# Keeping the node features of every second step in SBUF instead of those of the first 26 steps

## The chip, the cores and the metric

The kernel runs on one core of one Trainium2 chip. The metric is the device time of one execution in microseconds; the figure given for a kernel is the median of its runs. The engines are called as the profile calls them: PE (matrix products), PEld (its weight loads), DVE (vector), ACT (scalar), POOL (GpSimd) and SP (the sync engine, which here only issues DMAs).

## The reference, cut to what matters

A graph has 50,000 nodes with 128 features each (float32) and 25,000 edges, sorted by their target. Four layers run one after the other over the same edges:

```
h = x
for i in (0, 1):  h = relu(conv(h, i))
h = conv(h, 2)
   where conv(h, i) = segment_sum(h[src] * weight, dst) @ W_rel[i] + b_rel[i] + h @ W_root[i]
x = layernorm(x + h)
m = x[src] @ W[g] + b[g], with g = edge_type // 10        # one of three weight matrices by edge
x = layernorm(x + relu(segment_sum(m, dst) / max(in_degree, 1)))
```

So a layer gathers source rows of the whole table, sums them by target, and adds a product of the node's own features. The first three layers are numbered 0 to 2 here and in the code (`l`), the typed one 3 (`LAYERS`).

## The kernel before, in words

**Tiling.** The nodes are padded to 49 steps (`STEPS`) of 1,024; a step is two groups of 512 nodes, so a layer has 98 groups. The edges are 49 groups of 512. One step of a layer handles one step of nodes and, some steps ahead (`lead`, 4 or 5), one group of edges.

**Data paths.** POOL gathers source rows by indirect DMA (L645, four per edge group). The gathered or transformed edge rows are written to a table in DRAM (`plain_rows` in layers 1 and 2, `edge_rows` in layers 0 and 3) by DMAs that ACT issues (`write_edges`, L1395 and L1399). SP reads, for every node group, a packed word with its place in that table (L537) and issues three window loads from it (four in layer 3; L545 and L548), into a ring of four groups; a group's loads wait until PE has finished the group four before (L536). DVE builds the 0/1 or weighted placement matrices (`place`), and PE adds up `root_w` x own features (L1251) and windows x placement (L1260) in one PSUM bank. ACT takes the bank out (`features`, L1402): `next_t` (L1416) holds the features in transposed form, from which PE makes node rows (L1283, L1285); DVE copies the rows and ACT stores them to `h` in DRAM, where the next layer gathers them. In layers 2 and 3 DVE adds the residual and computes layernorm statistics, and ACT applies them (L1470).

**A node's own features between layers.** They are needed in transposed form by L1251 of the next layer. For the first 26 steps (`RES_STEPS`) ACT takes the bank out a second time into the SBUF tile `kept` (L1411). For the last 23 steps `next_t` is written to a DRAM table `spill` by a 512 KB DMA (`spill_step`, L1424) in layers 0 and 1, and read back in layers 1 and 2 into `feat_t`, which has room for two steps (`load_features`, L1433), one step before its use. In layer 0 `feat_t` is loaded from the input for all steps. In layer 2 the normalised rows of the first 26 steps go into `kept` too (L1467), and in layer 3 they are the residual (L1040); for the last 23 steps the residual is loaded from DRAM in 512 KB pieces (`load_residual`, L1444), one step ahead.

**Order of the work.** Each engine runs its own written-out program; semaphores are its only links. `walk` (L206) gives the order of steps: two steps written out, a loop of 6 bodies of 4 steps (the kept ones), two steps written out, a loop of 3 bodies (not kept), and the last steps written out. In its program for step m ACT first takes out the last group of step m-1, then issues the store of the rows of step m-2, the loads for step m+1, and the spill of step m-1 (all before the second group), and then the edge write. All of ACT's DMAs are in one queue, SP's in a second, POOL's in a third. `next_t` has room for two steps: before a group is written to it, ACT waits until the spill of the step two before has landed (L1415). At the start of a layer SP and ACT wait for all spills of the layer before, and POOL and SP for all stores of rows.

The functions that the diff touches, and what calls them, with the line numbers that the profile uses:

Of the kernel before, what the change touches and what calls it, by code (L numbers as in the profile page):

```python
# [21 lines left out]
F32 = mybir.dt.float32  # L22
# [35 lines left out]
RES_BODIES = 6  # L58
RES_STEPS = DRAIN + RES_BODIES * BODY
LOOPED = (STEPS - GATHER_LEAD) // BODY  # L60
RES_GROUPS = 2 * RES_STEPS
# [7 lines left out]
class At:  # L69
# [3 lines left out]
    def __init__(self, i, c, per, looped=False):  # L73
        self.i, self.c, self.per, self.looped = i, c, per, looped
        self.n = i * per + c

    def plus(self, k):
        return At(self.i, self.c + k, self.per, self.looped)
# [55 lines left out]
def step_of(g):  # L134

    return At(g.i, g.c // 2, g.per // 2, g.looped)


def spills(layers, slot):

    return min(layers, LAYERS - 1) * count(slot, 2, STEPS, RES_STEPS)


def spills_before(l, m):

    if l == LAYERS - 1 or m.kept:
        return 1 + spills(l, m.slot(2))
    return spills(l, m.slot(2)) + m.uses(2, STEPS, 0) - count(m.slot(2), 2, RES_STEPS)


def feat_uses(l, m):

    if l == 0:
        return m.uses(2, STEPS, 0)
    slot = m.slot(2)
    return (count(slot, 2, STEPS) + (l - 1) * count(slot, 2, STEPS, RES_STEPS)
            + m.uses(2, STEPS, 0) - count(slot, 2, RES_STEPS))


def resid_uses(l, m):  # L160

    if l < LAYERS:
        return m.uses(4, STEPS, 0)
    return count(m.slot(4), 4, STEPS) + m.uses(4, STEPS, 0) - count(m.slot(4), 4, RES_STEPS)
# [36 lines left out]
def first_group(m):  # L201

    return At(m.i, 2 * m.c, 2 * m.per, m.looped)


def walk(engine, step):  # L206
# [17 lines left out]
def gnn_kernel(nc, x, x_t, src, dst, dst_sorted, dst_lanes, dst_rows, dst_runs, etype, weight, w_rel, b_rel, w_root, w_typed, b_typed, out):  # L224
# [9 lines left out]
    spill = nc.dram_tensor("spill", (STEPS, D, 2 * GD), F32, kind="Internal").ap()  # L234
# [4 lines left out]
    with ExitStack() as ctx:  # L239
# [46 lines left out]
        kept = sb("kept", [P, RES_GROUPS * GD])  # L286
# [164 lines left out]
        s_spill = [sem(f"s_spill{b}") for b in range(2)]  # L451
# [25 lines left out]
        def _(sp):  # L477
# [55 lines left out]
            def fast():  # L533
# [29 lines left out]
                for l in range(LAYERS + 1):  # L563
# [25 lines left out]
        def _(pool):  # L589
# [30 lines left out]
            for ring in (*s_edge_st, *s_store, *s_spill):  # L620
# [108 lines left out]
        def _(dve):  # L729
# [175 lines left out]
            def fast():  # L905
# [123 lines left out]
                def residual(g):  # L1029
# [9 lines left out]
                    if g.kept:  # L1039
                        other = kept[:, bass.ds(GD * g.n, GD)].rearrange("p (j d) -> p j d", j=NG)  # L1040
# [116 lines left out]
        def _(pe):  # L1157
# [37 lines left out]
            def fast():  # L1195
# [38 lines left out]
                def nodes(l, g):  # L1234
# [9 lines left out]
                    if l < LAYERS:  # L1244
                        if l == 0 or not g.kept:

                            pe.wait_ge(s_feat[g.slot(4) // 2], 16 * feat_uses(l, step_of(g)))
                            feats_g = feat_t[:, g.slot(4) // 2, GD * (g.c % 2):GD * (g.c % 2 + 1)]
                        else:
                            feats_g = kept[:, bass.ds(GD * g.n, GD)]  # L1250
# [85 lines left out]
        def _(act):  # L1336
# [17 lines left out]
            def fast():  # L1354
# [47 lines left out]
                def features(l, g):  # L1402
# [7 lines left out]
                    if l < LAYERS - 1 and g.kept:  # L1410
                        act.activation(kept[:, bass.ds(GD * g.n, GD)], ps_node[b][:, :], func,  # L1411
# [3 lines left out]
                    act.wait_ge(s_spill[m.slot(2)], 16 * spills_before(l, m))  # L1415
# [3 lines left out]
                def spill_step(l, m):  # L1419

                    if l >= LAYERS - 1 or m.outside(STEPS) or m.kept:
                        return
                    act.wait_ge(s_next, nth(l * NGP + 2 * m.n + 1))
                    act.dma_start(spill[bass.ds(m.n, 1)].squeeze(0),  # L1424
                                  next_t[:, 2 * m.slot(2):2 * m.slot(2) + 2, :].rearrange("p g n -> p (g n)")
                                  ).then_inc(s_spill[m.slot(2)], 16)

                def load_features(l, m):
# [3 lines left out]
                    of = spill if l else x_t  # L1432
# [160 lines left out]
```

## Time and profile before

| | |
|---|---|
| runs | 1463.16, 1467.18 and 1479.16 us; median 1467.18 us |
| profiled execution | span 1471.9 us; no other time of it is given |
| busy | PE 1205.8 us (82%), DVE 997.2 (68%), POOL 835.0 (57%), ACT 727.9 (49%) |
| DMA | 403.04 MB in 293060 packets, mean 274 GB/s |
| ACT's queue of DMAs (q10) | 266.66 MB, 48.9% of the 16 engines' span |
| SP's queue (q1) | 83.67 MB, 21.4% |
| POOL's gathers (q0) | 51.78 MB, 12.9% |
| 512 KB spills and their loads | 46 and 46 |
| 512 KB residual loads of layer 3 | 23 |

All four layers run in one span, and they have different limits, so a mean over the span says little. Layer 0 does its steps from about 63 to 386 us, layer 1 from 416 to 713, layer 2 from 742 to 1062 and layer 3 from 1112 to 1466; between them the engines wait until rows are stored and first edges gathered. In each layer step 26 is the border between kept and spilled: about 237, 555, 897 and 1300 us. The DMA share counts how busy the 16 DMA engines were, 1.00 being all of them all the time.

### The profile page before, as it was taken

How to read it: one execution, taken by the hardware profiler on the slowest of the kernel's cores; microseconds unless marked ns; L12 is line 12 of the kernel's file. 1: busy time of each engine (PE TensorE's matmuls, PEld its weight loads, DVE VectorE, ACT ScalarE, POOL GpSimd, SP SyncE). 2: the span in 40 equal slices, each digit the busy share in tenths (PEclk: the TensorE clock that was granted, in tenths of full speed). 3: DMA queues.
4: the chain of work that ended last, by engine and by line, in shares of the span. 5: the costliest groups of instructions: out<-in, count | busy, mean ns of one | idle time of the engine just before them, and what ended most of it. 6: DMA issues, size and time to landing. Idle time of an engine off the chain costs nothing.

```text
span 1471.9 us, 36271 instructions
## 1 busy us (share of the span) xinstructions
PE 1205.8 (82%) x6476; PEld 866.7 (59%) x6476; DVE 997.2 (68%) x3908; ACT 727.9 (49%) x1674; POOL 835.0 (57%) x1153
## 2 busy tenths in 40 slices
PE   0799999999579997788478786777659999989984
PEld 0688888777458876566355554555425555545554
DVE  3566665555646554444369997787817999989997
ACT  0244443222134442122048886776824777767776
POOL 5776666551277776551377665553067666656620
PEclk9999999999889999999789999889979999999995
DMA  2699999999668889999679998999726676679985
GB/s 71 176 317 301 304 301 319 359 351 352 211 200 274 275 261 312 349 370 365 225 239 337 335 327 310 363 349 363 246 81 171 215 216 210 211 242 290 289 277 189
DMA packets 293060, 403.04 MB, mean 274 GB/s; under 512 B 43478, under 2 KB 202839, under 8 KB 292970
## 3 DMA queue, kind: packets, MB, share of 16 engines
q10 hardware_dynamic: 87120, 266.66, 48.9%
q1 hardware_dynamic: 180538, 83.67, 21.4%
q0 software_dynamic: 25312, 51.78, 12.9%
q14 instruction: 66, 0.54, 0.1%
q8 instruction: 24, 0.39, 0.1%
HBM read 222.77 MB, written 179.16 MB: 273 GB/s over the span
## 4 chain that ended last, share of the span: by engine, by line
PE 22%; DMA 18%; issue 17%; DVE 13%; SPq 12%; ACT 5%; POOL 5%; ACTq 3%; DVEq 1%; POOLq 0%
SPq L545 7%; PE ps_node L1260 6%; PE ps_node L1251 6%; DMA feat_t<-spill 5%; DVE ln_stats L998 5%; POOL gather_ring L645 5%; PE ps_pair L1283 4%; SPq L537 3%; DMA win<-edge_rows 3%; DMA win<-plain_rows 3%; DVE ps_pair L966 3%; ACT kept L1470 3%; ACT rows L1470 2%; DVE ln_mv L1009 2%; PE ps_pair L1219 2%
## 5 line engine op out<-in xcount | busy, mean ns | idle before, releaser
L645 POOL DMA_INDIRECT gather_ring<-h,src_ring x588 | 569.2, 968 | 254.7 <-issue 146.9
L1260 PEld LDWEIGHTS ps_node<-place,win 128*128 128x128 f32 x1764 | 290.0, 197 | 231.9 <-issue 181.8
L1260 PE MATMUL ps_node<-place,win 128*128 128x171 f32 (+1 forms) x1764 | 320.5, 318 | 68.2 <-DMA win<-plain_rows 62.3
L1416 ACT ACTIVATE next_t<-ps_node,rel_bt 128x512 f32<-128x512 f32 x294 | 200.0, 680 | 256.1 <-PE ps_node L1260 219.7
L940 DVE TENSOR_SCALAR place<-iota_row,window_node,window_weight 128x171 f32<-128x171 f32 (+1 forms) x882 | 281.4, 375 | 0.4
L979 DVE COPY rows<-ps_pair 128x512 f32<-128x512 f32 x196 | 135.4, 691 | 190.5 <-PE ps_pair L1283 187.8
L1251 PE MATMUL ps_node<-feat_t,root_w 128*128 128x512 f32 x380 | 207.2, 628 | 53.0 <-DMA feat_t<-spill 50.2
L1470 ACT ACTIVATE rows<-resid,ln_shift,ln_rstd 128x128 f32<-128x128 f32 x576 | 235.8, 481 | 22.6 <-issue 22.5
L645 POOL DMA_INDIRECT gather_ring<-in_x,src_ring x196 | 187.9, 959 | 70.8 <-issue 56.1
L1283 PE MATMUL ps_pair<-rel_w,next_t 128*128 128x128 f32 x1568 | 207.1, 275 | 1.8 <-ACT next_t L1416 1.6
L1283 PEld LDWEIGHTS ps_pair<-rel_w,next_t 128*128 128x128 f32 x1568 | 196.7, 191 | 3.0 <-ACT next_t L1416 2.0
L1228 PE MATMUL ps_pair<-typed_w,edge_t 128*128 128x384 f32 x392 | 171.8, 520 | 0.0
L998 DVE BATCH_NORM_STATS2 ln_stats<-resid 128x6 f32<-128x128 f32 x784 | 169.2, 278 | 0.1
L1411 ACT ACTIVATE kept<-ps_node,rel_bt 128x512 f32 (+1 forms) x104 | 71.5, 687 | 194.6 <-PE ps_node L1260 146.2
L1264 PE MATMUL ps_node<-win,place 112*128 112x128 f32 x784 | 121.5, 302 | 32.1 <-DVE place L931 31.9
L1264 PEld LDWEIGHTS ps_node<-win,place 112*128 112x128 f32 x784 | 102.3, 204 | 53.3 <-DVE place L931 29.1
L632 POOL COPY src_ring<-src_tab 128x4 int32 (+1 forms) x196 | 38.6, 197 | 160.4 <-DMA h<-rows 139.9
L1453 ACT ACTIVATE ln_std<-ln_mv,eps_col 128x4 f32<-128x4 f32 x196 | 57.7, 294 | 118.9 <-DVE ln_mv L1009 102.0
L966 DVE COPY_PREDICATED ps_pair<-taken,ps_pair 128x256 f32<-128x256 int32 x196 | 83.3, 425 | 45.9 <-PE ps_pair L1230 37.1
L985 DVE TENSOR_TENSOR resid<-ps_pair,resid 128x512 f32<-128x512 f32 x98 | 67.3, 686 | 64.5 <-PE ps_pair L1285 61.8
L1251 PE MATMUL ps_node<-kept,root_w 128*128 (+1 forms) x208 | 109.2, 607 | 0.8 <-issue 0.8
L1368 ACT ACTIVATE edge_t<-ps_edge_t 128x512 f32<-128x512 f32 x98 | 58.4, 596 | 78.9 <-PE ps_edge_t L1205 44.8
(113 smaller groups left out, 1140.3 us busy)
## 6 DMA issues: line engine op xcount, KB each, us to landing
h<-rows ACTq DMA_DIRECT2D x121, 512.0 KB
win<-plain_rows SPq DMA_DIRECT2D x588, 64.0 KB
edge_rows<-edge_out ACTq DMA_DIRECT2D x98, 264.0 KB
feat_t<-in_x_t ACTq DMA_DIRECT2D x49, 512.0 KB
plain_rows<-gather_ring ACTq DMA_DIRECT2D x98, 256.0 KB
resid<-in_x ACTq DMA_DIRECT2D x49, 512.0 KB
out_x<-rows ACTq DMA_DIRECT2D x49, 512.0 KB
spill<-next_t ACTq DMA_DIRECT2D x46, 512.0 KB
```

The costliest lines, as they stand in the source:

```text
L645: pool.indirect_dma_start(out=gather_ring[:, k.slot(4), j, 0:D], out_offset=None, in_=h_tabs[l][:, :], in_offset=bass.IndirectOffsetOnAxis ...
L940: op = dve.tensor_scalar(place[:, at, lo:hi], iota_row[:, 0:hi - lo], window_node[:, col], window_weight[:, col], ALU.is_equal, ALU.mult)
L966: dve.copy_predicated(typed_rows(h, 0), mask, typed_rows(h, t)).then_inc(s_second if t == 1 else s_third, 1)
L979: dve.tensor_copy(rows[:, m_slot, half, :], ps_rows[g.slot(2)][:, :].rearrange("p (j d) -> p j d", j=NG)).then_inc(s_rows, 1)
L998: op = dve.bn_stats(ln_stats[:, b, j, :], pre[:, step_of(g).slot(4), NG * g.slot(2) + j, :])
L1228: pe.matmul(bank, edge_t[:, k.slot(2), j * P:(j + 1) * P], typed_w[:, :, :].rearrange("p a b -> p (a b)"), start=True, stop=False)
L1251: pe.matmul(bank[:, :], root_w[:, l, :], feats_g, start=True, stop=False)
L1260: op = pe.matmul(bank[:, lo:hi], rows_j[:, 0:D], place_j, start=False, stop=(j == kind.count - 1))
L1264: op = pe.matmul(bank[:, j * D:(j + 1) * D], place_j, rows_j[:, 0:D], start=True, stop=True)
L1283: op = pe.matmul(to, of, rel_w[:, l + 1, :], start=True, stop=True)
L1416: act.activation(next_t[:, g.slot(4), :], ps_node[b][:, :], func, bias=rel_bt[:, l:l + 1]).then_inc(s_next, 1)
L1470: op = act.activation(to, pre[:, m.slot(4), NG * g.slot(2) + j, :], ACT.Identity, bias=ln_shift[:, b, j:j + 1], scale=ln_rstd[:, b, j:j + 1])
```

## The change

`kept` now holds the even steps (25 of 49, `KEPT_STEPS`), and the odd ones (24, `SPILLED`) go through `spill`. Which of the two a step is follows from its place in the loop body, so `walk` needs one loop of 10 bodies (`LOOPED`) where it had two loops and two written-out steps between them. From layer 1 on, features are loaded from `spill` three steps ahead of their use (`m.plus(3)`), into the two halves of `feat_t` in turn, the first one at the start of the layer. The spills share one semaphore, and ACT waits for it only before it writes `next_t` for an odd step. In layer 2, ACT waits for free `rows` only in odd steps. SP no longer waits for the spills at the start of a layer; ACT still does, and at the start of layer 3 ACT now waits for all stores of rows too. The diff, cut:

```diff
-RES_BODIES = 6
-RES_STEPS = DRAIN + RES_BODIES * BODY
 LOOPED = (STEPS - GATHER_LEAD) // BODY
-RES_GROUPS = 2 * RES_STEPS
+KEPT_STEPS = len(range(0, STEPS, 2))
+SPILLED = len(range(1, STEPS, 2))
+KEPT_GROUPS = 2 * KEPT_STEPS
...
     @property
     def kept(self):
-        return self.n * BODY < RES_STEPS * self.per if isinstance(self.n, int) else self.looped
+        return (self.c * BODY // self.per) % 2 == 0
+    @property
+    def pair_c(self):
+        return self.c * BODY // self.per // 2
+    @property
+    def pair_n(self):
+        return self.i * (BODY // 2) + self.pair_c
+    @property
+    def kept_group(self):
+        return 2 * self.pair_n + (self.c % 2 if self.per == 2 * BODY else 0)
...
 def spills_before(l, m):
-    if l == LAYERS - 1 or m.kept:
-        return 1 + spills(l, m.slot(2))
-    return spills(l, m.slot(2)) + m.uses(2, STEPS, 0) - count(m.slot(2), 2, RES_STEPS)
+    return 1 + spills(l) + (m.pair_n if l < LAYERS - 1 else 0)
+def feat_slot(l, m):
+    return m.pair_c % 2 if l else m.slot(2)
...
     for m in range(DRAIN):
         step(At(0, m, BODY))
-    with engine.Fori(0, RES_BODIES) as i:
+    with engine.Fori(0, LOOPED) as i:
         for c in range(BODY):
-            step(At(i, DRAIN + c, BODY, True))
-    for m in range(RES_STEPS, RES_STEPS + DRAIN):
-        step(At(RES_BODIES, m - RES_BODIES * BODY, BODY))
-    behind = RES_STEPS + DRAIN - (RES_BODIES + 1) * BODY
-    with engine.Fori(RES_BODIES + 1, LOOPED) as i:
-        for c in range(BODY):
-            step(At(i, behind + c, BODY))
-    for m in range(LOOPED * BODY + behind, STEPS + DRAIN):
+            step(At(i, DRAIN + c, BODY))
+    for m in range(DRAIN + LOOPED * BODY, STEPS + DRAIN):
         step(At(m // BODY, m % BODY, BODY))
...
                         for b in range(2):
                             sp.wait_ge(s_store[b], 16 * (1 + stores(l, b)))
-                            sp.wait_ge(s_spill[b], 16 * (1 + spills(l, b)))
...
                     m = step_of(g)
-                    act.wait_ge(s_spill[m.slot(2)], 16 * spills_before(l, m))
+                    if not m.kept:
+                        act.wait_ge(s_spill, 16 * spills_before(l, m))
                     act.activation(next_t[:, g.slot(4), :], ps_node[b][:, :], func,
...
-                    of = spill if l else x_t
-                    act.dma_start(feat_t[:, m.slot(2), :], of[bass.ds(m.n, 1)].squeeze(0)
-                                 ).then_inc(s_feat[m.slot(2)], 16)
+                    of = spill[bass.ds(m.pair_n, 1)] if l else x_t[bass.ds(m.n, 1)]
+                    at = feat_slot(l, m)
+                    act.dma_start(feat_t[:, at, :], of.squeeze(0)).then_inc(s_feat[at], 16)
...
-                    act.wait_ge(s_store[m.slot(2)], 16 * m.uses(2, STEPS, l))
+                    if l == LAYERS or not g.kept:
+                        act.wait_ge(s_store[m.slot(2)], 16 * m.uses(2, STEPS, l))
...
-                        for b in range(2):
-                            act.wait_ge(s_spill[b], 16 * (1 + spills(l, b)))
-                    load_features(l, At(0, 0, BODY))
+                        act.wait_ge(s_spill, 16 * (1 + spills(l)))
+                        if l == LAYERS:
+                            for b in range(2):
+                                act.wait_ge(s_store[b], 16 * (1 + stores(l, b)))
+                    load_features(l, At(0, 1 if l else 0, BODY))
...
                             if not b:
-                                if l and isinstance(m.n, int) and m.n == RES_STEPS:
-                                    load_features(l, m)
-                                load_features(l, m.plus(1))
-                                if l == LAYERS and isinstance(m.n, int) and m.n == RES_STEPS:
-                                    load_residual(l, m)
+                                load_features(l, m.plus(3 if l else 1))
                                 if not (l < LAYERS and isinstance(m.n, int) and m.n == 0):
                                     load_residual(l, m.plus(1))
```

## Rows read from the trace of the kernel before

**Rows 1.** Stretches: window, length, five engines' busy us (count), PEclk, DMA share, GB/s.
```profile
63.00:237.00 174.00, 173.74 (x1159) 148.09 (x1158) 109.32 (x343) 81.92 (x133) 117.98 (x170) 1.00 0.95 304
237.00:386.00 149.00, 141.82 (x907) 116.68 (x907) 85.36 (x277) 38.90 (x61) 60.14 (x86) 1.00 1.00 344
416.00:555.00 139.00, 136.12 (x804) 108.40 (x804) 79.03 (x200) 64.23 (x102) 109.47 (x137) 0.99 0.82 263
555.00:713.00 158.00, 130.25 (x741) 100.13 (x740) 71.05 (x183) 32.19 (x47) 69.55 (x87) 0.98 0.99 346
742.00:897.00 155.00, 123.45 (x610) 84.80 (x609) 140.26 (x699) 121.05 (x293) 112.77 (x142) 0.98 0.97 319
897.00:1062.00 165.00, 123.44 (x552) 87.43 (x552) 128.75 (x647) 114.08 (x279) 65.83 (x82) 0.89 0.94 329
1112.00:1300.00 188.00, 176.16 (x841) 99.30 (x842) 174.36 (x705) 131.21 (x371) 125.78 (x189) 1.00 0.68 205
1300.00:1466.00 166.00, 140.75 (x645) 84.12 (x643) 150.65 (x650) 119.39 (x333) 66.95 (x103) 0.89 0.83 265
390.00:430.00 40.00, 16.12 (x74) 12.31 (x73) 21.16 (x55) 6.11 (x10) 29.32 (x37) 0.66 0.47 145
```

**Rows 2.** L1416, one per node group: ns min/median/max, first and last start, six stretches.
```profile
L1416 ACT ACTIVATE next_t<-ps_node,rel_bt x54: 678/678/688, 63.0 to 236.5; 128x512 f32<-128x512 f32 x54
...
L1416 ACT ACTIVATE next_t<-ps_node,rel_bt x45: 682/688/690, 236.5 to 386.8; 128x512 f32<-128x512 f32 x45
...
L1416 ACT ACTIVATE next_t<-ps_node,rel_bt x51: 679/680/698, 416.5 to 553.6; 128x512 f32<-128x512 f32 x51
...
L1416 ACT ACTIVATE next_t<-ps_node,rel_bt x46: 680/687/688, 556.3 to 710.6; 128x512 f32<-128x512 f32 x46
...
L1416 ACT ACTIVATE next_t<-ps_node,rel_bt x51: 665/668/688, 742.0 to 894.3; 128x512 f32<-128x512 f32 x51
...
L1416 ACT ACTIVATE next_t<-ps_node,rel_bt x47: 663/668/688, 897.4 to 1061.3; 128x512 f32<-128x512 f32 x47
```

**Rows 3.** The chain of waits in order of time: start us, us, what.
```profile
545.66 3.38 DMA win<-plain_rows
...
556.21 6.40 DMA feat_t<-spill
...
669.29 9.96 DMA win<-plain_rows
...
897.36 6.83 DMA feat_t<-spill
...
1300.16 6.60 DMA resid<-h
```

**Rows 4.** Who waited for whom: total us, times, longest; 555 to 713, then 897 to 1062.
```profile
PE ps_node L1251 <- DMA feat_t<-spill: 15.8, 14, 6.2
...
PE ps_node L1251 <- DMA feat_t<-spill: 34.4, 17, 8.5
```

**Rows 5.** DMA queues: packets, MB, share of the 16 engines' span.
```profile
q10 hardware_dynamic: 87120, 266.66, 48.9%
```

**Rows 6.** The chain of waits by line, 440 to 540 us only.
```profile
by line: SPq L545 54.4%; issue 27.6%; SPq L537 15.3%; SPq L536 1.4%; SPq L211 0.7%; SPq L558 0.4%; SPq L559 0.3%
```

**Rows 7.** SP's word load L537: 442 to 550, 576 to 700, 776 to 893 us.
```profile
L537 SPq TENSOR_LOAD <-words x39: 266/272/1058, 444.2 to 549.4; - x39
...
L537 SPq TENSOR_LOAD <-words x37: 267/764/1449, 575.4 to 696.5; - x37
...
L537 SPq TENSOR_LOAD <-words x40: 265/273/1818, 776.6 to 890.7; - x40
```

**Rows 8.** L1044, the residual of layer 3, by group.
```profile
L1044 DVE SCALAR_TENSOR_TENSOR resid<-ps_node,kept x52: 659/692/693, 1114.0 to 1300.1; 128x512 f32<-128x512 f32 x52
...
L1044 DVE SCALAR_TENSOR_TENSOR resid<-ps_node,resid x46: 656/686/692, 1306.9 to 1460.9; 128x512 f32<-128x512 f32 x46
```

More of the change, by code:

```diff
@@ L69, with __init__ @@
 class At:
-    def __init__(self, i, c, per, looped=False):
-        self.i, self.c, self.per, self.looped = i, c, per, looped
+    def __init__(self, i, c, per):
+        self.i, self.c, self.per = i, c, per
         self.n = i * per + c
     def plus(self, k):
-        return At(self.i, self.c + k, self.per, self.looped)
+        return At(self.i, self.c + k, self.per)
     def slot(self, ring):
@@ L134, in step_of, with spills @@
 def step_of(g):
-    return At(g.i, g.c // 2, g.per // 2, g.looped)
-def spills(layers, slot):
-    return min(layers, LAYERS - 1) * count(slot, 2, STEPS, RES_STEPS)
+    return At(g.i, g.c // 2, g.per // 2)
+def spills(layers):
+    return min(layers, LAYERS - 1) * SPILLED
 def spills_before(l, m):
-    if l == LAYERS - 1 or m.kept:
-        return 1 + spills(l, m.slot(2))
-    return spills(l, m.slot(2)) + m.uses(2, STEPS, 0) - count(m.slot(2), 2, RES_STEPS)
+    return 1 + spills(l) + (m.pair_n if l < LAYERS - 1 else 0)
+def feat_slot(l, m):
+    return m.pair_c % 2 if l else m.slot(2)
 def feat_uses(l, m):
@@ L201, in first_group @@
 def first_group(m):
-    return At(m.i, 2 * m.c, 2 * m.per, m.looped)
+    return At(m.i, 2 * m.c, 2 * m.per)
 def walk(engine, step):
@@ L284, in gnn_kernel @@
         words = sb("words", [1, 2 * NGP], I32)
-        kept = sb("kept", [P, RES_GROUPS * GD])
+        kept = sb("kept", [P, KEPT_GROUPS * GD])
         src_ring = sb("src_ring", [P, 4, NG], I32)
@@ L450, in gnn_kernel @@
         s_next = sem("s_next")
-        s_spill = [sem(f"s_spill{b}") for b in range(2)]
+        s_spill = sem("s_spill")
         s_back = sem("s_back")
@@ L619, in _ @@
                 pool.sem_inc(ring, CREDIT)
-            for ring in (*s_edge_st, *s_store, *s_spill):
+            for ring in (*s_edge_st, *s_store, s_spill):
                 pool.sem_inc(ring, 16)
@@ L1039, in residual @@
                     if g.kept:
-                        other = kept[:, bass.ds(GD * g.n, GD)].rearrange("p (j d) -> p j d", j=NG)
+                        other = kept[:, bass.ds(GD * g.kept_group, GD)].rearrange("p (j d) -> p j d", j=NG)
                     else:
@@ L1245, in nodes @@
                         if l == 0 or not g.kept:
-                            pe.wait_ge(s_feat[g.slot(4) // 2], 16 * feat_uses(l, step_of(g)))
-                            feats_g = feat_t[:, g.slot(4) // 2, GD * (g.c % 2):GD * (g.c % 2 + 1)]
+                            at = feat_slot(l, step_of(g))
+                            pe.wait_ge(s_feat[at], 16 * feat_uses(l, step_of(g)))
+                            feats_g = feat_t[:, at, GD * (g.c % 2):GD * (g.c % 2 + 1)]
                         else:
-                            feats_g = kept[:, bass.ds(GD * g.n, GD)]
+                            feats_g = kept[:, bass.ds(GD * g.kept_group, GD)]
                         pe.matmul(bank[:, :], root_w[:, l, :], feats_g, start=True, stop=False)
@@ L1423, in spill_step @@
                     act.wait_ge(s_next, nth(l * NGP + 2 * m.n + 1))
-                    act.dma_start(spill[bass.ds(m.n, 1)].squeeze(0),
+                    act.dma_start(spill[bass.ds(m.pair_n, 1)].squeeze(0),
                                   next_t[:, 2 * m.slot(2):2 * m.slot(2) + 2, :].rearrange("p g n -> p (g n)")
-                                  ).then_inc(s_spill[m.slot(2)], 16)
+                                  ).then_inc(s_spill, 16)
                 def load_features(l, m):
@@ L1479, in store @@
                     if l == LAYERS - 1 and m.kept:
-                        of = kept[:, bass.ds(2 * GD * m.n, 2 * GD)].rearrange("p (j d) -> p j d", j=2 * NG)
+                        of = kept[:, bass.ds(GD * m.kept_group, 2 * GD)].rearrange("p (j d) -> p j d", j=2 * NG)
                     else:
```

15 lines of the change are left out of this document (6 added, 9 removed).

## The prediction

> **What bounds the kernel now.** First I cut the span at the layer borders and at step 26, because no mean over the span speaks of a stage. [rows 1] has one line for each half of each layer. Read the PE column against the length, and then the DMA share. Layer 0's kept half keeps PE busy for 173.7 of 174 us at a DMA share of 0.95; its spilled half has 141.8 of 149 at 1.00. Layer 1's kept half has 136.1 of 139 at only 0.82; its spilled half falls to 130.3 of 158, at 0.99. Layer 2 has a DMA share of 0.97 and 0.94, and a DVE that is busy 140.3 of 155 us in the kept half. Layer 3 is below 0.9 in both halves. So the kernel alternates between a bound by PE (kept halves of layers 0 and 1) and one by the DMA engines (spilled halves), and layer 1 has unused DMA time in one half and too little in the other.
>
> Then the pace: [rows 2] has first and last start of the one instruction that ACT does for each group. Two groups are a step, so a step takes (236.5 - 63.0) / 53 x 2 = 6.55 us in layer 0 kept, 6.83 spilled; 5.48 in layer 1 kept, 6.86 spilled; 6.09 in layer 2 kept, 7.13 spilled.
>
> Then the chain of waits at the borders [rows 3]: at 556.21, 897.36 and 1300.16 a load of a spilled step or of a residual is issued when it is already needed, and 6.40, 6.83 and 6.60 us of the chain pass in it. Without these, the spilled pace is (154.3 - 6.4) / 45 x 2 = 6.57 in layer 1 and (163.9 - 6.8) / 46 x 2 = 6.83 in layer 2. After the border the loads one step ahead still come late: PE waited for them 15.8 us in layer 1 and 34.4 us in layer 2 in all, the border included [rows 4].
>
> A second limit lies close behind. In layer 1's kept half the chain is SP's own queue, 54% the window loads and 15% the word load [rows 6]: SP is as slow as PE there.
>
> **The change, part by part.**
>
> *More transfers.* 48 spills and loads instead of 46 and 46, and 24 residual loads instead of 23: one spill more in layers 0 and 1 each, one load more in layers 1 and 2 each, one residual in layer 3. ACT's queue moved 266.66 MB in 48.9% of 1471.9 us [rows 5], 2.70 us per MB, so 512 KB (0.524 MB) cost 1.42 us of the DMA engines. That is 2.8 us of DMA time in layer 1, 1.4 in layers 0, 2 and 3, before anything hides it.
>
> *Layer 0.* DMA work is 0.95 x 174 + 1.00 x 149 = 314 us of the 323; with one spill more 315.7, a mean share of 0.977. PE's floor is the kept pace, 49 x 6.55 = 321. Both limits stand within 2% of the 323 us that it takes now. The ends are -2 us (PE alone) and +6 (a share no better than the kept half's 0.95: 315.7 / 0.95 = 332, less what the last steps without gathers give back). I take +1: the spilled half shows that 1.00 is held for 149 us.
>
> *Layer 1.* DMA work is 0.82 x 139 + 0.99 x 158 = 270.4 us of 297. Two transfers are added, and two loads (of steps 1 and 3) go out at the layer's start, where the share is 0.47 (the last line of [rows 1]) and nothing is hidden behind them: net 270.4. A mean share of 0.97 would need 279 us, a gain of 18; PE's floor of 49 x 5.48 = 269 is below that. SP stands against it. Its word load takes 272 ns in the kept half and 764 in the spilled one (medians) [rows 7], with SP never ahead. Half of the groups with 0.5 us more are 49 x 0.5 = 24 us on top of the floor of 269, so 293 and a gain of 4. Which end? In layer 2's kept half, at a share of 0.97, the load is at 273 again [rows 7], so busy DMA engines alone don't stretch it. I take 14, nearer to the DMA end.
>
> *Layer 2.* Work 0.97 x 155 + 0.94 x 165 = 305.5 us of 320; one load more, and two loads moved into the start: 304. At a share of 0.985 that is 309, a gain of 11. The lower end is the border wait alone less one slower step, 6.8 - 0.7 = 6. DVE's floor (140.3 us in 25.5 steps, 5.5 us a step) binds in the last steps, where gathers have ended. I take 7.
>
> *Layer 3.* Neither half is DMA-bound, and a kept and a loaded residual cost DVE the same (692 and 686 ns) [rows 8]. Only the border goes: 6.8 us from the last kept to the first loaded group, where 186.1 / 51 = 3.65 is the usual distance: 3. The first load is now issued one step and a half before its use, behind nothing.
>
> *Waits.* ACT's wait for a spill before `next_t` (odd steps only) keeps its distance of two steps. What stands behind it on ACT is the whole rest of the step: store, loads, the next groups' outputs; PE waits for `next_t` one group later. A spill goes out after the features of its second group and must have landed three groups later: 1.5 steps less some 0.9 us of ACT's issues, so 7.7 us at 5.75 us a step. No row gives a spill's landing; the same size on the same queue took 6.40 to 6.83 us [rows 3], the slowest transfer there 9.96. At the first the wait costs nothing; at the second the period of two steps can't be under 9.96 + 0.9 + 2.7 = 13.5 us, 6.8 a step, which would put layer 1 at 333 us and the kernel 36 us above its present time in that layer. I take 0, by the row of equal size. SP's dropped wait and ACT's new one for stores are worth 0: at the layer's start the gathers wait for the same stores, and windows wait for the gathers. One loop less is worth under 1 us: it stands in no row.
>
> *Sum.* -1 + 14 + 7 + 3 = 23 us. Against the profiled execution: 1471.9 - 23 = 1449. Its span is 4.7 us above the median of the runs, so the forecast is 1467.2 - 23 = 1444.
>
> **A rule beside the rows.** The highest rate that [rows 1] shows is 346 GB/s at a share of 0.99, and I used the share as the ceiling. The Trainium skill, in "Perfetto Trace Analysis", section "Engine Utilization", calls about 120% of 358 GB/s (430) the practical ceiling of a core that runs alone. By it the DMA engines would bind nowhere here, and the rival "all kept" below would be the forecast; the trace disagrees, since its engines are fully busy at 346.
>
> **Rivals.**
>
> *All kept (10%).* The spilled halves are slow because loads come late, not because DMA time is short; three steps of lead then bring every step to the kept pace. For it: the waits of [rows 4]. Against it: 0.99 and 1.00 in [rows 1]. Layer 0 gains 23 x 0.28 = 6, layer 1 23 x 1.09 + 6.4 = 31, layer 2 23 x 0.74 + 6.8 = 24, layer 3 three: 64, so 1403.
>
> *Steps keep their own pace (28%).* Odd steps take the spilled pace, even ones the kept; nothing evens out within two steps, since the rings are that short. Only the borders go, 6.4 + 6.8 + 3, less one spilled step for a kept one in three layers, 1.1 + 0.7 + 0.3: 14, so 1453.
>
> *Windows (7%), slower.* With spills in every part of a layer, SP's windows land late everywhere. At 545.66, before the border, one took 3.38 us, at 669.29 9.96 [rows 3]. Its place is the ring of four groups: at layer 1's kept pace SP has 4 x 2.74 = 11.0 us from the release of a slot to its use, and some 2.8 of that go to the word and three issues (SP's pace in that half). Above a landing of 8 us it decides, and all steps run at the spilled pace: layer 0 +7, layer 1 26 x 1.09 - 6.4 = +22, layer 2 26 x 0.74 - 6.8 = +12, layer 3 -3: +38, so 1505. The Trainium skill, in "DMA: Bandwidth & Descriptors", section "Queues, rings and completion order", says that a transfer's semaphore write lands only after every earlier write from the same DMA engine, across its queues, which speaks for this rival; no row here separates the two.
>
> *The spill wait (5%)*, with the ends above: from no gain in layer 1 upward, so 1458 or more.
>
> **How the numbers follow.** The forecast has 50%; its own range is the sum of the ends: 2 + 18 + 11 + 3 = 34 gained to -6 + 4 + 6 + 3 = 7, 1433 to 1460. For eight in ten the range goes to 1425 below, part of the way to all kept, and to 1465 above, past steps that keep their own pace; left out are windows and most of the two 10% and 5% cases. One per cent (14.7 us, to 1452.5) is about what a measurement tells from no change. Faster: 0.88 of the forecast's 50, all 10, a third of the 28: 63. Slower: the 7 and a little of the 5: 9. Within: 28.
>
> **What would show it.** The waits of 6.4, 6.8 and 6.6 us at the borders are gone and PE no longer waits for `feat_t<-spill`. The rows of L1416 have one pace over a whole layer, about 5.7 to 5.9 us a step in layer 1, 6.4 to 6.6 in layer 2, 6.6 to 6.7 in layer 0, and the DMA share of layer 1 is 0.95 or more from 430 us on. Wrong would be: layer 1 above 6.1 a step (then look whether SP's word load stays at 0.7 us, ACT waits for spills, or PE for windows), layer 0 above 6.8, or a share well under 0.95 at an uneven pace.

## The result, and the profile after

The changed kernel takes 1495.70 us (median of 4 runs, 1490.09 to 1503.12), beside 1473.17 for the kernel before (4 runs, 1463.16 to 1493.11). The ratio is 1.0135, with a 95% interval of 1.0087 to 1.0184: slower, with the whole interval above 1, where 1444 us and a gain of 1.6% were forecast. The profiled execution took 1503.12 us, with a span of 1501.2; it is the longest of the four, which matters below.

The same stretches of the profile after, by layer (window, length, five engines' busy us, PEclk, DMA share, GB/s; they answer to the pairs of lines of [rows 1]):

```profile
63.00:402.00 339.00, 323.73 (x2078) 266.17 (x2076) 194.24 (x621) 121.37 (x192) 177.56 (x255) 1.00 0.94 311
432.00:743.00 311.00, 269.41 (x1545) 211.17 (x1544) 150.01 (x381) 95.26 (x148) 178.41 (x222) 0.97 0.89 296
772.00:1080.00 308.00, 238.52 (x1156) 165.40 (x1156) 268.45 (x1342) 235.22 (x570) 179.06 (x223) 0.96 0.99 336
```

Layers 0 and 1 have a lower DMA share than before, and yet take longer: nothing is full there any more, neither PE (323.7 of 339 us, 269.4 of 311) nor the DMA engines (0.94 and 0.89). Layer 2 is as forecast, at 0.99 throughout.

The pace, by the first and last `next_t` of each layer (L1426 is L1416 of before, [rows 2]):

```profile
L1426 ACT ACTIVATE next_t<-ps_node,rel_bt x98: 679/682/691, 63.3 to 401.9; 128x512 f32<-128x512 f32 x98
...
L1426 ACT ACTIVATE next_t<-ps_node,rel_bt x98: 679/682/688, 432.3 to 742.9; 128x512 f32<-128x512 f32 x98
...
L1426 ACT ACTIVATE next_t<-ps_node,rel_bt x98: 662/669/688, 772.3 to 1080.0; 128x512 f32<-128x512 f32 x98
```

That is 338.6, 310.6 and 307.7 us, where the kernel before took 323.8, 296.8 and 319.4. The stretch from the last of these to the first node product of layer 3 grew from 51.5 to 67.6 us, and layer 3 fell from 346.7 to 341.2. The balance: +14.8, +13.8, -11.7, +16.1, -5.5, and +1.7 for the other stretches, 29.2 of the 29.3 us between the two spans.

The waits that the change was to take away are gone. From the page after, on PE's product of the spilled features (busy us, mean ns | idle before it <- what ended most of it):

```profile
L1260 PE MATMUL ps_node<-feat_t,root_w 128*128 128x512 f32 x388 | 206.2, 614 | 9.9 <-DMA feat_t<-in_x_t 9.7
```

No load from `spill` is waited for any more, where 15.8 and 34.4 us were [rows 4]. What is late next? SP's own waits between 63 and 390 us, in layer 0 (total us, times, longest), of the kernel before:

```profile
SPq L537 <- PE ps_node L1260: 38.2, 57, 1.7
...
SPq L559 <- DMA edge_rows<-edge_out: 7.4, 11, 1.6
```

and of the changed kernel:

```profile
SPq L568 <- DMA edge_rows<-edge_out: 32.3, 23, 3.0
SPq L546 <- PE ps_node L1269: 15.1, 23, 1.1
```

SP used to wait mostly for PE, which only means that it was ahead. Now it waits for ACT's edge writes to land (23 times, about once in two steps; 21 of these writes had been issued 1.9 to 2.5 us behind a spill), and its windows go out late for that. The chain of waits between 100 and 350 us of the changed kernel, by line, begins accordingly:

```profile
by line: DMA win<-edge_rows 37.5%; DMA feat_t<-in_x_t 13.5%; PE ps_node L1269 11.3%; PE ps_node L1260 8.5%; SPq L557 8.5%; PE ps_pair L1292 6.4%; issue 6.1%; SPq L546 3.5%; PE ps_pair L1227 3.2%; PE ps_edge_t L1213 1.6%; DVE place L948 1.5%
```

And this is what ACT issues in one even and one odd step of layer 0 (timeline: start, us, what):

```profile
288.04 0.35 ACTq L1494 DMA_DIRECT2D h<-rows  x1
288.56 0.40 ACTq L1444 DMA_DIRECT2D feat_t<-in_x_t  x1
289.20 0.60 ACTq L1434 DMA_DIRECT2D spill<-next_t  x1
...
291.34 0.37 ACTq L1408 DMA_DIRECT2D edge_rows<-edge_out  x1
...
293.30 0.34 ACTq L1494 DMA_DIRECT2D h<-rows  x1
...
293.80 0.39 ACTq L1444 DMA_DIRECT2D feat_t<-in_x_t  x1
...
299.17 0.34 ACTq L1408 DMA_DIRECT2D edge_rows<-edge_out  x1
```

In the even step three transfers of 512 KB go out within 1.2 us, and the edge write, which SP waits for, 2.1 us behind the last of them in the same queue. By the semaphores that the writes raise, the edge writes of layer 0 landed 6.9 us after their issue in even steps and 3.9 us in odd ones (medians). The order is not new: in the spilled half of the kernel before, every step has it. But there the edge write stood 4.2 us behind the spill and landed after 5.1 us (medians), and SP waited 6.4 us in 149 for it.

### The profile page after: what moved, and what is told of

Its sections match the earlier page's. It is cut to its first block, busy times and chain, and to the rows that moved or that the text cites. A ratio compares the mean times of both kernels' runs of the same rounds, so it can differ in the third digit from the quotient of the medians.

```text
span 1501.2 us, 36681 instructions
## 1 busy us (share of the span) xinstructions
PE 1221.3 (81%) x6476; PEld 865.3 (58%) x6476; DVE 996.0 (66%) x3908; ACT 727.9 (48%) x1670; POOL 825.1 (55%) x1153
## 3 DMA queue, kind: packets, MB, share of 16 engines
q0 software_dynamic: 25312, 51.78, 12.8%
## 4 chain that ended last, share of the span: by engine, by line
DMA 25%; issue 17%; PE 16%; SPq 15%; DVE 15%; POOL 3%; ACT 3%; ACTq 2%; DVEq 2%; POOLq 0%
SPq L554 8%; DMA win<-edge_rows 8%; DMA win<-plain_rows 7%; DVE ln_stats L1006 5%; PE ps_node L1269 5%; DMA plain_rows<-gather_ring 5%; SPq L546 4%; PE ps_node L1260 3%; DMA feat_t<-in_x_t 3%; POOL gather_ring L653 3%; DVE ps_pair L974 3%; SPq L557 3%; PE ps_pair L1292 3%; PE ps_pair L1236 2%; DVE ln_mv L1017 2%
## 5 line engine op out<-in xcount | busy, mean ns | idle before, releaser
L1269 PEld LDWEIGHTS ps_node<-place,win 128*128 128x128 f32 x1764 | 284.0, 195 | 301.6 <-issue 190.6
L1426 ACT ACTIVATE next_t<-ps_node,rel_bt 128x512 f32<-128x512 f32 x294 | 199.8, 680 | 260.4 <-PE ps_node L1269 196.9
L1481 ACT ACTIVATE rows<-resid,ln_shift,ln_rstd 128x128 f32<-128x128 f32 x584 | 239.3, 481 | 10.5 <-issue 10.2
L653 POOL DMA_INDIRECT gather_ring<-in_x,src_ring x196 | 187.6, 957 | 66.5 <-issue 52.8
L1292 PE MATMUL ps_pair<-rel_w,next_t 128*128 128x128 f32 x1568 | 210.5, 278 | 5.8 <-ACT next_t L1426 5.8
L1292 PEld LDWEIGHTS ps_pair<-rel_w,next_t 128*128 128x128 f32 x1568 | 200.1, 194 | 7.2 <-ACT next_t L1426 7.2
L1236 PE MATMUL ps_pair<-typed_w,edge_t 128*128 128x384 f32 x392 | 182.4, 549 | 0.0
L1273 PE MATMUL ps_node<-win,place 112*128 112x128 f32 x784 | 120.4, 300 | 29.3 <-DVE place L939 29.1
L920 DVE COPY window_weight<-win 128x3 f32 (+1 forms) x98 | 18.8, 192 | 133.9 <-DMA win<-edge_rows 133.9
L1260 PE MATMUL ps_node<-kept,root_w 128*128 (+1 forms) x200 | 104.4, 604 | 0.8 <-issue 0.8
```

Of the source, the lines that this page charges most:

```text
L653: pool.indirect_dma_start(out=gather_ring[:, k.slot(4), j, 0:D], out_offset=None, in_=h_tabs[l][:, :], in_offset=bass.IndirectOffsetOnAxis ...
L1236: pe.matmul(bank, edge_t[:, k.slot(2), j * P:(j + 1) * P], typed_w[:, :, :].rearrange("p a b -> p (a b)"), start=True, stop=False)
L1260: pe.matmul(bank[:, :], root_w[:, l, :], feats_g, start=True, stop=False)
L1269: op = pe.matmul(bank[:, lo:hi], rows_j[:, 0:D], place_j, start=False, stop=(j == kind.count - 1))
L1273: op = pe.matmul(bank[:, j * D:(j + 1) * D], place_j, rows_j[:, 0:D], start=True, stop=True)
L1292: op = pe.matmul(to, of, rel_w[:, l + 1, :], start=True, stop=True)
```

## The experiments

Three theories were set against each other. A, bursts: store, load and spill stand together in the even step, and what the windows need queues behind them. B, the spill wait: ACT waits for spills before `next_t`, which shows in layer 1 of the changed kernel and in no other layer (total us, times, longest):

```profile
ACT next_t L1426 <- DMA spill<-next_t: 28.6, 11, 4.1
```

C, bytes: any spill traffic in every part of a layer makes windows late. The parts of every kernel, from the first and last `next_t` (layer 3: node product) in its one profiled execution, in us, and the ratio of its time to the kernel before timed beside it:

| kernel | layer 0 | 1 | 2 | 2 to 3 | 3 | ratio, 95% interval |
|---|---|---|---|---|---|---|
| before | 323.8 | 296.8 | 319.4 | 51.5 | 346.7 | 1 |
| e8, before again | 326.1 | 301.7 | 313.9 | 52.5 | 344.4 | one run |
| changed | 338.6 | 310.7 | 307.7 | 67.6 | 341.2 | 1.0135 (1.0087 to 1.0184) |
| e1, half spills | 325.8 | 295.3 | 311.6 | 63.6 | 342.7 | 0.9900 (0.9863 to 0.9937) |
| e2, lead of two | 334.2 | 298.6 | 305.5 | 53.6 | 341.0 | 0.9952 (0.9910 to 0.9993) |
| e3, longer next_t | 330.6 | 314.0 | 308.8 | 63.6 | 343.5 | 1.0025 (0.9992 to 1.0058) |
| e4, no spill in layer 1 | 341.6 | 278.7 | 303.3 | 67.6 | 342.2 | one run |
| e5, before + border loads | 327.2 | 293.8 | 304.4 | 63.3 | 347.2 | 0.9883 (0.9820 to 0.9946) |
| e6, e1 + e2 | 323.6 | 295.4 | 307.2 | 63.5 | 346.7 | 0.9876 (0.9827 to 0.9924) |
| e7, filler | 338.6 | 309.3 | 310.7 | 52.8 | 341.4 | 1.0078 (1.0036 to 1.0121) |
| e9, e3 + spill last | 316.6 | 294.5 | 304.1 | 63.7 | 346.0 | 0.9815 (0.9747 to 0.9882) |
| e10, e5 + filler | 326.6 | 296.7 | 310.1 | 55.0 | 346.7 | 0.9891 (0.9831 to 0.9952) |
| e11, e6 + filler | 321.2 | 292.9 | 309.8 | 59.7 | 346.2 | 0.9803 (0.9753 to 0.9854) |
| e12, e9 + e2 + filler | 321.6 | 295.0 | 317.9 | 55.4 | 343.7 | 0.9826 (0.9781 to 0.9870) |

e8 says how far one profile can be trusted: the parts of the kernel before repeat within 2.3, 4.9, 5.5, 1.0 and 2.3 us. In layer 0 there is a wider measure: the changed kernel, e2, e4 and e7 have the same code there, and took 334.2 to 341.6 us. (The expectations of e1 to e4 give the layers 2 to 3 us shorter than the table, in all kernels alike.)

**e1_half_spills.** Each spill in two halves.

```diff
-                    act.wait_ge(s_next, nth(l * NGP + 2 * m.n + 1))
-                    act.dma_start(spill[bass.ds(m.pair_n, 1)].squeeze(0), next_t[...two groups...]).then_inc(s_spill, 16)
+                    act.wait_ge(s_next, nth(l * NGP + 2 * m.n + half))
+                    act.dma_start(spill[bass.ds(m.pair_n, 1), :, GD * half:GD * half + GD].squeeze(0),
+                                  next_t[:, 2 * m.slot(2) + half, :]).then_inc(s_spill, 16)
...
                                     write_edges(l, m.plus(lead(l)))
+                                spill_step(l, m, 0)
...
-                                spill_step(l, m.plus(-1))
+                                spill_step(l, m.plus(-1), 1)
```

> The changed kernel with each 512 KB spill sent as two of 256 KB, the first half a step earlier (odd step, after the edge write), the second where the whole one was. Layers are measured by the rows of next_t, first to last: 336 us in layer 0, 308 in layer 1, 305 in layer 2 in the changed kernel, 321, 294 and 317 before. Theory A (bursts: store, load and spill stand in the same, even step, windows queue behind them, and in odd steps the DMA engines have nothing to make up with): layer 0 falls to about 325 to 328, layer 1 to about 295, layer 2 stays at 305. Theory B (ACT's wait for the spill): layer 1 falls by the 29 us or less that ACT waits there, layer 0 stays at 336. Theory C (the spill's bytes themselves, in every part of a layer, make windows late): both within 3 us of 336 and 308.

Layer 0 fell by 12.8 us and layer 1 by 15.4, with the same bytes: C is out. In layer 1 ACT still waited 21.0 us for spills, against 28.6, so that wait can account for half of the 15 us at the most.

**e2_lead_two.** Loads two steps ahead, in the odd step.

```diff
-                                load_features(l, m.plus(3 if l else 1))
+                                load_features(l, m.plus(2 if l else 1))
```

> The changed kernel with the spilled features loaded two steps ahead instead of three, which puts the load in odd steps and leaves the spill in even ones; the landing (7 us) still has more than a step to spare. Only layers 1 and 2 can change. Theory A (bursts): layer 1 falls from 308 to about 295, layer 2 by a few us below 305. Theory B (spill wait) : layer 1 falls too, but only as far as ACT's wait on the spill (29 us in all) shrinks in the trace. Theory C (bytes): both within 3 us.

Layer 1 fell by 12.1 us. The 4 us in layer 0, where the edit does nothing, are scatter. Here ACT's wait for spills falls from 28.6 to 6.2 us in the whole kernel, so this run alone would fit B as well as A.

**e3_next_ring.** Room for two spills in flight.

```diff
-        next_t = sb("next_t", [P, 4, GD])
+        next_t = sb("next_t", [P, 6, GD])
+def next_slot(g):
+    m = step_of(g)
+    return g.c % 2 if m.kept else 2 + 2 * (m.pair_c % 2) + g.c % 2
...
-        s_spill = sem("s_spill")
+        s_spill = [sem(f"s_spill{b}") for b in range(2)]
```

> The changed kernel with next_t two groups longer, so that odd steps alternate between two places and a spill may take four steps to land instead of two; nothing else moves. Theory B (spill wait): ACT's 29 us of waiting in layer 1 go, and layer 1 falls from 308 to 285 to 295; layer 0, where no such wait shows, stays at 336. Theory A and C: the wait goes, but windows are late as before, so layer 1 falls by 5 us at the most and layer 0 stays.

ACT no longer waits for spills at all, and layer 1 took 314.0 us, not less than 310.7. B falls: taking the wait away gives nothing back. Layer 0 took 8.0 us less than the changed kernel, which no theory said; 3.6 of it lie below the lowest of the four profiles with the changed kernel's layer 0, and that stays unexplained.

**e4_no_spill_l1.** Layer 2 loads what layer 0 spilled, so its values are others.

```diff
-    return min(layers, LAYERS - 1) * SPILLED
+    return min(layers, 1) * SPILLED
...
-                    if l >= LAYERS - 1 or m.outside(STEPS) or m.kept:
+                    if l >= 1 or m.outside(STEPS) or m.kept:
```

> The changed kernel without the 24 spills of layer 1 (layer 2 loads what layer 0 spilled, so it computes on other data of the same size); all loads stay. It prices the spill writes in layer 1: 24 x 1.42 = 34 us of DMA time. Theory C (bytes) and A (bursts) both: layer 1 falls from 308 to about 270, PE's pace of 5.48 us a step. Theory B: the same through the wait that is gone. If layer 1 stays above 290, the loads or something else is what is slow. Layers 0 and 2 stay at 336 and 305.

Layer 1 took 278.7 us, 32 less than the changed kernel, for 24 x 1.42 = 34 us of DMA time. Without the writes, the loads three steps ahead cost little; beside the writes their place is worth 12.1 us (e2). This run takes the bytes, the burst and nearly all of ACT's wait away together, so it prices the writes and doesn't choose between the theories.

**e5_border_loads.** The kernel before, with only the border's loads moved.

```diff
                     load_features(l, At(0, 0, BODY))
+                    for c in range(2 if l else 0):
+                        load_features(l, At(RES_BODIES, RES_STEPS - RES_BODIES * BODY + c, BODY))
...
-                                if l and isinstance(m.n, int) and m.n == RES_STEPS:
-                                    load_features(l, m)
-                                load_features(l, m.plus(1))
+                                if not (l and isinstance(m.n, int) and m.n == RES_STEPS):
+                                    load_features(l, m.plus(1))
```

> The kernel before (first 26 steps kept) with one thing done: the features of steps 26 and 27 are loaded at the start of layers 1 and 2, when feat_t is free, instead of at the border. If the border waits were the cost of the kernel before: layer 1 falls from 297 to 290 and layer 2 from 319 to 313 (rows of next_t), 13 us in all. If the DMA work that was put off at the border is only done later (the engines are full behind it): under 5 us in all.

Against the two profiles of the kernel before, layer 1 is 3 and 8 us shorter and layer 2 is 10 and 15, and the ratio is 0.9883. PE still waits 39.1 us for loads from `spill`, where it waited 50.2, but never longer than 3.5 us. The border waits were real time, and two loads placed earlier recover as much of layers 1 and 2 as all the rest together does in e6.

**e6_half_lead2.** The edits of e1 and e2 together, which make the steps more even.

> The changed kernel with both evenings together: spills in two halves and loads two steps ahead. Alone they gave 326, 295 and 312 us, and 334, 299 and 306 us, for layers 0, 1 and 2 (changed kernel 339, 311 and 308). Theory A (bursts): layer 0 at 326, layer 1 at 285 to 290 (every step has the same 768 KB and 256 KB), layer 2 at 306: some 12 us better than either alone, a ratio of 0.985 to 0.99 to the kernel before. If each evening does no more than shorten ACT's wait for a spill: layer 1 at 295 again, ratio 0.99 to 0.995.

Layer 0 came out as said (323.6), layer 1 at 295.4: no sum of the two gains, so theory A's 285 to 290 was missed, and it is the other theory's figure, although e3 had spoken against that one. The ratio, 0.9876, lies in A's range. Evening out further brings nothing once layer 1 is at 295; why not, no run shows.

**e7_filler.** Work for PE while it waits for the first edges of layer 3.

```diff
+                    for _ in range(14 if l == LAYERS else 0):
+                        pe.matmul(ps_node[0][:, :], root_w[:, 0, :], feat_t[:, 0, 0:GD], start=True, stop=True)
                     edges_here = not passes_edges(l)
```

> The changed kernel with 14 added products of 128x512 on PE between layers 2 and 3, into a bank that nobody reads, while PE waits for the first gathered edges. From the last next_t of layer 2 to the first node product of layer 3 it is 51.5 us in the kernel before, 67.6 in the changed one, 63.6, 53.6, 63.6 and 67.6 in the four others. If the difference is only the granted clock of PE in the edge work there: the clock stays at 1.0 through it and the stretch is 50 us or less. If it is gathers, stores or the new wait of ACT: 64 to 68 us again. Layers 0 to 2 stay at 339, 311 and 308.

The stretch fell to 52.8 us, not to 50 or less, and nothing else moved by more than 3 us. The changed kernel between layers 2 and 3 (columns as above):

```profile
1088.00:1100.00 12.00, 1.09 (x4) 0.71 (x4) 0.00 (x0) 0.60 (x1) 6.79 (x11) 0.50 0.22 72
1100.00:1110.00 10.00, 6.62 (x13) 2.54 (x13) 0.86 (x2) 1.05 (x3) 8.06 (x14) 0.50 0.21 53
1110.00:1120.00 10.00, 10.00 (x19) 3.64 (x18) 1.72 (x4) 2.02 (x6) 7.93 (x14) 0.50 0.25 73
...
1130.00:1140.00 10.00, 10.00 (x21) 4.09 (x20) 2.48 (x6) 2.13 (x7) 5.17 (x9) 0.50 0.46 120
```

and with the added products:

```profile
1091.00:1101.00 10.00, 7.60 (x21) 3.19 (x19) 0.00 (x0) 0.60 (x1) 6.87 (x11) 1.00 0.13 35
1101.00:1111.00 10.00, 6.73 (x17) 2.78 (x18) 0.86 (x2) 1.22 (x3) 7.99 (x14) 0.66 0.19 51
1111.00:1121.00 10.00, 10.00 (x37) 4.25 (x37) 3.66 (x9) 3.70 (x10) 8.01 (x14) 1.00 0.33 103
```

In the third line of each PE is listed as busy all the time (10.00 us of 10), and it does 37 products at a granted clock of 1.00 where it does 19 at 0.50, 2.4 against 1.2 GHz. The clock was not at 1.00 throughout (0.66 from 1101 to 1111 us), but with the added products 14.8 of the 16.1 us are gone, and ACT's new wait and the transfers are still there. So the longer stretch of this profile is the clock. The times don't show it: the two kernels have overlapping intervals (1.0036 to 1.0121 and 1.0087 to 1.0184).

**e8_before_again.** The kernel before, profiled a second time.

> The kernel before, unchanged, for a second profile. How far do its parts repeat? Layers 0 to 3 were 324, 297, 319 and 347 us. If the stretch between layers 2 and 3 (51.5 us) depends on when the clock is granted and not on the change, it may come out anywhere from 51 to 68 here too; the layers should repeat within 4 us.

The stretch came out at 52.5, next to the first profile's 51.5. Two profiles don't show that it is always so short in this kernel: e8's time, 1474.25 us, is below all but two of the runs of the same kernel timed beside it (1471.04 to 1493.06 us, the longer ones mostly with a lower mean granted clock). Nor does the stretch go with the layout of the features: e5, with the layout of before, took 63.3 us, and e2, with the changed one, 53.6. Over all kernels it ranges from 51.5 to 67.6. What decides it, no run shows.

**e9_ring_spill_last.** e3, with the spill behind the edge write.

```diff
                                 if l < LAYERS:
                                     write_edges(l, m.plus(lead(l)))
+                                spill_step(l, m.plus(-1))
...
                             if not b:
-                                spill_step(l, m.plus(-1))
```

> The longer next_t of e3_next_ring (so that the spill wait can't bind), and the whole 512 KB spill is issued half a step later, behind the edge write of the same step instead of ahead of it. Bytes, burst and queue are the same; only the order on ACT's queue changes. In layer 0, SP waited for edge writes to land 7 us in the kernel before, 32 in the changed one, 22 with the longer next_t, and layer 0 took 324, 339 and 331 us. If the edge write's place behind the burst is what makes windows late: SP's wait in layer 0 falls to 10 us or less, layer 0 to 323 to 327, and layer 1 from 314 to under 305. If it is the number of bytes in the even step, whatever their order: layer 0 stays at 331 to 339 and layer 1 at 311 to 314.

This is the pair that says most. SP's waits in layer 0 of e3:

```profile
SPq L574 <- DMA edge_rows<-edge_out: 21.6, 17, 2.5
SPq L552 <- PE ps_node L1275: 16.8, 32, 1.1
```

and of e9:

```profile
SPq L552 <- PE ps_node L1275: 26.6, 54, 1.0
...
SPq L574 <- DMA edge_rows<-edge_out: 2.6, 6, 0.8
```

The chain between 100 and 350 us in e9 is PE's own work again, 24.3%, 24.0% and 23.5% in its first three lines:

```profile
by line: PE ps_node L1266 24.3%; PE ps_node L1275 24.0%; PE ps_pair L1298 23.5%; PE ps_pair L1233 11.4%; DMA feat_t<-in_x_t 9.1%; PE ps_edge_t L1219 5.9%; DMA win<-edge_rows 2.9%; issue 0.6%; SPq L563 0.4%; ACTq L1500 0.3%; DVE rows L993 0.
```

And the pace of layers 0 and 1:

```profile
L1432 ACT ACTIVATE next_t<-ps_node,rel_bt x98: 678/687/691, 62.9 to 379.5; 128x512 f32<-128x512 f32 x98
...
L1432 ACT ACTIVATE next_t<-ps_node,rel_bt x98: 678/681/688, 409.8 to 704.4; 128x512 f32<-128x512 f32 x98
```

Layer 0 took 316.6 us against 330.6 and layer 1 294.5 against 314.0. The same bytes on the same queue, with the spill half a step later and behind the edge write, are 33 us faster, and so say the ratios (0.9815 and 1.0025). The ratio of e9 beats both kernels of the case. The one loop, the shared counting of spills and SP's dropped wait were not tried by themselves, but e9 keeps the loop and the dropped wait and is faster than the kernel before.

The expectation says that only the order changes. That is not so: half a step later, the spill also stands apart from the store and the load. Spills of layer 0 landed 4.6 us after their issue in e9 and 7.9 in e3 (medians), so the burst is gone as well. Whether the order behind the edge write or the spreading of the burst gives the time back, no run separates; e1, which moves half of every spill out of the burst, gave 12.8 and 15.4 us.

**e10_border_filler** and **e11_half_lead2_filler.** e5 and e6 with the added products.

> The kernel before with the two border loads at the start of layers 1 and 2 and the 14 added products on PE between layers 2 and 3. Sum of the parts seen: layers 327, 294, 304 and 347 us, and 52.8 us or less between layers 2 and 3 (63.3 without the added products, 51.5 in the kernel before): 1459 us of span, a ratio of 0.98 to 0.99 to the kernel before. If the clock between the layers comes out as it likes, whatever PE does there: 0.988 as without them.

> The changed kernel with spills in halves, loads two steps ahead and the 14 added products. Layers 324, 295, 307 and 342 to 347 us, 52.8 us or less between layers 2 and 3 (63.5 without): 1460 us of span, a ratio of 0.98. Against e10_border_filler it should come out the same within half a per cent: then keeping every second step has no worth of its own beyond the border.

e10 came out at 0.9891, at the upper end: its border gain in layer 2 was smaller in this profile (310.1), and the stretch took 55.0. e11 came out at 0.9803 with a stretch of 59.7, the added products notwithstanding. They differ by 0.9%, more than the half per cent said, but their intervals touch (0.9831 to 0.9952 and 0.9753 to 0.9854); whether the alternation is worth something beyond the border is not settled by this pair.

**e12_all.** e9, e2 and the added products.

> The changed kernel with all that helped: the longer next_t, the spill behind the edge write, loads two steps ahead, and the 14 added products between layers 2 and 3. e9_ring_spill_last (ratio 0.9815) had layers of 317, 295, 304 and 346 us and 63.7 us between layers 2 and 3. If the place in ACT's queue was the whole cost, loads one step nearer change layers 1 and 2 by less than 4 us, and the stretch between the layers takes 53 to 60 us: a ratio of 0.973 to 0.98. If loads in odd steps delay the edge writes of odd steps instead (they stand ahead of them too), layer 1 comes out 5 us or more above 295 and the ratio at 0.98 to 0.985.

0.9826: no better than e9 (0.9815) or e11 (0.9803), and the three can't be told apart. Layer 1 kept its figure (295.0), layer 0 took 321.6 against 316.6, the stretch fell to 55.4, but layer 2 took 317.9 against 304.1 in e9, where under 4 us were expected. One profile can scatter by 5.5 us there; the rest stays open.

## Why the prediction was wrong, step by step

**The bound of each stage** was read rightly, and the border waits were what they seemed: 6.40 and 6.83 us in the chain [rows 3], and they went, here and in e5. As signs of being wrong the prediction named layer 0 above 6.8 us a step and layer 1 above 6.1, or a DMA share well under 0.95: the profile after has 7.0, 6.4 and, in layer 1, 0.89.

**Layer 0, "I take +1"** is the step that failed first: +14.8 us (+12.5 against e8). **Layer 1, "I take 14, nearer to the DMA end"** failed with the wrong sign: 13.8 us lost (9.0 against e8) where 14 were to be gained. Both sums put the DMA work of a whole layer against its length, as if a mean share of 0.97 could be reached whatever the order and spacing of the transfers; the 1.00 of layer 0's spilled half was held with the same transfers in every step, not in every second one. The trace after has shares of 0.94 and 0.89 and engines that wait. In layer 0 three 512 KB transfers of an even step stood close ahead of the edge write on ACT's queue; SP waits for that write before it can issue the next windows, and PE for the windows. e9 shows that the place of the spill is what counts: moved behind the edge write and out of the burst, it gives back 14.0 and 19.5 us. In layer 1 the path is not shown: SP itself waited only 8.9 us for edge writes there, against 4.3 before. The order could be read in the kernel's text: the spill before the second group, the edge write in it. I counted what each step moves, and not what stands behind it in the queue.

**The rival "windows"** (7%) named the right late transfer, and I gave it too little. Its price was wrong both ways: it put all three layers at the spilled pace, but layer 2, which writes no spill, got faster (307.7 us), and with the same bytes issued at another place (e9) layers 0 and 1 don't lose at all. Whether the sentence of the Trainium skill beside it plays a part ("DMA: Bandwidth & Descriptors", "Queues, rings and completion order": a semaphore's write waits for earlier writes of that DMA engine across queues), no run shows. The same section states that on each DMA engine the descriptors of a ring, its part of one queue, are consumed in order. The trace agrees with it: 21.6 us of waiting for edge writes with the spill ahead of them, 2.6 with the spill behind them; but a spread burst would shorten the wait too.

**The spill wait, "I take 0".** ACT did wait, 28.6 us in layer 1, so the landing of 6.40 to 6.83 us was the wrong row to lean on. That 0 was still the right price is luck, not the reasoning: the wait came, but without any such wait (e3) layer 1 took 314.0.

**SP's word load** stood against the gain, and its row after lies between the two halves of before (272 and 764 ns, [rows 7]):

```profile
L546 SPq TENSOR_LOAD <-words x79: 266/476/1886, 444.0 to 697.3; - x79
```

In layer 1 of e9 its median is 310 ns between 500 and 700 us, against 462 in the same stretch of the changed kernel. In e3 it is shorter still, 278 ns, and layer 1 took 314.0 us there, so the word load does not explain the loss.

**Layer 2, "I take 7"**: 11.7 us against the first profile of the kernel before and 6.2 against the second. Right in kind and size.

**Layer 3, 3 us**: 5.5 and 3.2. Right.

**Not in the sum at all**: 16.1 us between layers 2 and 3, by PE's granted clock. The new wait of ACT was priced at 0 there, rightly (e7). That the clock in the edge work of layer 3 can differ by so much was not thought of. That the change makes it lower is not shown: e5 has the long stretch with the layout of before, e2 a short one with the changed layout, and the profiled execution of the changed kernel (1503.12 us) is 7.4 us above the median of its runs. Without this stretch the profile of the changed kernel is still 13.2 us longer than the first of the kernel before.

**The rule beside the rows**: the ceiling of 430 GB/s that the Trainium skill gives ("Perfetto Trace Analysis", "Engine Utilization") is as far off as before; layer 2 after runs for 308 us at a share of 0.99 with 336 GB/s.

## What to carry to other kernels

When a change makes a transfer periodic, write down the queue's content in order for a whole period, and look for what somebody waits for behind it: a mean DMA share hides it. The transfer that the chain needs goes first in its queue; bulk that nobody waits for soon goes behind it, and apart from other bulk. And try the smallest edit against the observed wait first: here two loads issued earlier (e5) gave 1.2%, where the new layout alone lost 1.4%.

## What the runs showed of the hardware

PE can be listed as busy for tens of microseconds without its clock rising: in the changed kernel 10.00 of 10 us at 0.50 (1.2 GHz) in each of the three stretches from 1110 to 1140 us. In the kernel before the same edge work was at 1.00 (2.4 GHz) from 1091 us on, 30 us after its end of layer 2, where the changed kernel still had 0.50 at 1140 us, 60 us after its end of layer 2 (columns as above):

```profile
1081.00:1091.00 10.00, 6.45 (x16) 2.71 (x16) 0.86 (x2) 1.52 (x4) 8.14 (x14) 0.64 0.20 53
1091.00:1096.00 5.00, 5.00 (x18) 2.11 (x18) 1.71 (x4) 1.85 (x5) 3.92 (x8) 1.00 0.31 98
```

In both kernels the edge work starts after PE has waited 16.7 us for gathered rows, at a clock that has fallen to 0.50. The layout does not decide it: in e5, which is the kernel before with two loads moved, the clock stayed down too.

```profile
1075.00:1085.00 10.00, 10.00 (x19) 3.64 (x18) 2.46 (x6) 1.85 (x5) 8.01 (x14) 0.50 0.24 73
1085.00:1095.00 10.00, 10.00 (x19) 3.56 (x19) 1.83 (x5) 2.48 (x7) 5.39 (x10) 0.50 0.24 69
```

The Trainium skill, in "TensorE: Matmul & The Clock Gate", Part 1, says that activity releases the throttle; with PE listed as busy for 10.00 of 10 us at 0.50, the trace of the changed kernel does not agree in these stretches. Whatever decides, 16 us, 1% of this kernel, hang on it.
